# Two long attentions by chunks of 512 queries, with score matmuls issued as four column strips

### What is the reference?

```python
# attention 0 (not causal); b, n, H, HD = 1, 2048, 16, 8
scores = jnp.einsum('bhqd,bhkd->bhqk', q, k) / SCALING
att = jax.nn.softmax(scores, axis=-1)
out = jnp.einsum('bhal,bhlv->bhav', att, v)
...
# attention 1 (causal; B * T = 4 * 256 is replaced by one sequence of 2048)
scores = jnp.einsum('bqhd,bkhd->bhqk', q, k) * SCALE
scores = scores + causal_bias
attn = jax.nn.softmax(scores, axis=-1)
out = jnp.einsum('bhqk,bkhd->bqhd', attn, v)
```

### Which lines change?

- The units run by steps of a head's chunk of 512 neighbouring queries (64 steps of up to 16 key blocks); before, they ran by key block, over queries strided by tile.
- Each score matmul becomes four matmuls of 32 columns of stationary data, each writing 32 partitions of the same bank; so do the mask matmuls. The padding rows go.
- The four value matmuls of a group are now four key blocks of one chunk: each strip holds a partial sum. ScalarE copies the bank out at the end of a step, and GpSimd folds the four strips with two copies and two additions. In causal diagonal groups that open a step, three strips are first cleared by matmuls with zeros.
- Maxima are folded, split and turned for each step: VectorE folds, GpSimd splits, TensorE turns (bfloat16), ScalarE copies, SyncE loads three rows. They run ahead of the units by 0.375 of a head (0.62 if causal).
- The loops over heads are written out, and query and key stacks hold three heads in turn. The later division reads the queries in the new order.

```diff
+KROWS = ROWS + PARTS
 def attention_units(causal):
+    return [(h * NC + c, kb, max(0, kb - c * TPC) if causal else 0)
+            for h in range(H) for c in range(NC) for kb in range((c + 1) * TPC if causal else NT)]
...
+STACKS = 3
+PV_LAG = 4
+TURN_LAG = 8
+LEAD = (0.375, 0.62)
+
+def max_plan(units, mtiles, causal):
+    unit_work = np.array([(TPC - first) * P + CH for _, _, first in units], float)
+    tile_work = np.array([n + 80 for _, _, _, _, n in mtiles], float)
+    unit_at = (np.cumsum(unit_work) - unit_work) / unit_work.sum() * H
+    tile_end = np.cumsum(tile_work) / tile_work.sum() * H
...
+        while k < len(mtiles) and (tile_end[k] <= unit_at[u] + LEAD[causal] or mtiles[k][0] <= g):
+            now.append(k)
...
+            def split_max(g, folds):
...
+                nc.gpsimd.tensor_copy(m_cols[:, s, 0, :], neg_max[:, s, :]).then_inc(m_split, 1)
+                pool.wait_ge(m_split, 4 * g + 1)
+                nc.gpsimd.tensor_tensor(m_rest[:, :], neg_max[:, s, :], m_cols[:, s, 0, :],
+                                        ALU.subtract).then_inc(m_split, 1)
...
+            def fold_out(g, splits):
...
+                nc.gpsimd.tensor_copy(lower[0:64, :], outs[64:128, g % 2, :]).then_inc(halved, 1)
+                pool.wait_ge(halved, 3 * g + 1)
+                nc.gpsimd.tensor_tensor(halves[:, :], outs[0:64, g % 2, :], lower[:, :], ALU.add).then_inc(halved, 1)
+                pool.wait_ge(halved, 3 * g + 2)
+                nc.gpsimd.tensor_copy(lower[0:VW, :], halves[VW:2 * VW, :]).then_inc(halved, 1)
+                pool.wait_ge(halved, 3 * g + 3)
+                nc.gpsimd.tensor_tensor(mem.heads_out[VW * c:VW * (c + 1), h * CH:(h + 1) * CH],
+                                        halves[0:VW, :], lower[0:VW, :], ALU.add).then_inc(out_folded, 1)
...
+            quarters = [slice(r, r + VW) for r in range(0, P, VW)]
+            def max_tile(k):
...
-                    mm = nc.tensor.matmul(out[:, a:a + m],
-                                          QS[0:MROW, bass.ds(h * T + i * P, P)],
-                                          KS[0:MROW, bass.ds(h * T + (key0 + a), m)],
-                                          start=True, stop=not masked)
+                for r in quarters:
+                    mm = nc.tensor.matmul(out[r, 0:n], QS[0:ROWS, s, i * P + r.start:i * P + r.stop],
+                                          KS[0:ROWS, s, key0:key0 + n], start=True, stop=not masked)
+                if masked:
+                    for r in quarters:
+                        mm = nc.tensor.matmul(out[r, n - P:n], mem.ident_bf[:, r], mem.hide_later_keys[:, :],
                                               start=False, stop=True)
...
+            def exp_unit(u):
...
+                for r in quarters:
+                    mm = nc.tensor.matmul(out[r, 0:n], KS[0:KROWS, s, kb * P + r.start:kb * P + r.stop],
+                                          QS[0:KROWS, s, c * CH + first * P:(c + 1) * CH],
+                                          start=True, stop=not masked)
...
+            def pv(b):
...
+                    if units[four[-1]][2]:
+                        for j in range(1, TPC):
+                            nc.tensor.matmul(ps_out[VW * j:VW * (j + 1), :], none[:, :],
+                                             mem.ident_bf[:, :].unsqueeze(1).broadcast_to([P, TPC, P]),
+                                             start=True, stop=False, skip_group_check=True)
+                for j, u in enumerate(four):
+                    _, kb, first = units[u]
+                    cleared = opens and units[four[-1]][2] and j > 0
+                    mm = nc.tensor.matmul(ps_out[VW * j:VW * (j + 1), first * P:CH], v_head[:, h % 2, kb, :],
+                                          probs[:, b % PROB_SLOTS, j, first * P:CH],
+                                          start=opens and not cleared, stop=ends_step(b), skip_group_check=True)
...
+            def save(g):
+                act.wait_ge(pv_done, units_before[g + 1] // TPC)
+                if g >= 2:
+                    act.wait_ge(out_folded, g - 1)
+                nc.scalar.activation(outs[:, g % 2, :], ps_out[:, :], ACT.Copy).then_inc(out_taken, 1)
```

More of the change, by code:

```diff
@@ L81, in max_tiles @@
 def max_tiles(causal):
     tiles = []
[L84 to L89, removed]
-    return tiles
[L93 to L105, removed]
@@ L108, in max_schedule @@
[L108 to L136, removed]
@@ L139 @@
-TURN = -1
-MAX_KEYS = 512
+    for h in range(H):
+        for c in range(NC):
+            for j in range(TPC):
+                keys = (c * TPC + j + 1) * P if causal else T
+                for part, key0 in enumerate(range(0, keys, CH)):
+                    tiles.append((h * NC + c, j, part, key0, min(CH, keys - key0)))
+    return tiles
 MAX_SLOTS = 3
@@ L143 @@
 PROB_SLOTS = 3
-PACE = [(0.25, 3, 4), (0.25, 3, 4)]
+STACKS = 3
[7 more added lines that the diff above has]
+    tile_end = np.cumsum(tile_work) / tile_work.sum() * H
+    plan, k, items, turns = [], 0, 0, []
+    for u, (g, _, _) in enumerate(units):
+        now = []
+        while k < len(mtiles) and (tile_end[k] <= unit_at[u] + LEAD[causal] or mtiles[k][0] <= g):
+            now.append(k)
+            items, k = items + 1, k + 1
+            if k == len(mtiles) or mtiles[k][0] != mtiles[k - 1][0]:
+                turns.append((mtiles[k - 1][0], items + TURN_LAG))
+            if turns and items >= turns[0][1]:
+                now.append(-1 - turns.pop(0)[0])
+        while turns and (items >= turns[0][1] or turns[0][0] <= g):
+            now.append(-1 - turns.pop(0)[0])
+        items += 1
+        plan.append(now)
+    return plan
 def attention(nc, mem, name, causal):
@@ L155, in attention, with groups_after, ends_step @@
     mtiles = max_tiles(causal)
[L156 to L177, removed]
+    plan = max_plan(units, mtiles, causal)
+    NU, NG, STEPS = len(units), len(units) // TPC, H * NC
+    units_before = [sum(x[0] < g for x in units) for g in range(STEPS + 1)]
+    tiles_before = [sum(x[0] < g for x in mtiles) for g in range(STEPS + 1)]
+    unit_at, turn_at, count = [], {}, 0
+    for now in plan:
+        for k in now:
+            if k < 0:
+                turn_at[-1 - k] = count
+                count += 1
+        unit_at.append(count)
+        count += 1
+    def groups_after(u):
+        if u == NU - 1:
+            return [NG - 2, NG - 1]
+        return [(u - 3 - PV_LAG) // TPC] if u % TPC == 3 and u >= 3 + PV_LAG else []
+    def ends_step(b):
+        return b * TPC + TPC == units_before[units[b * TPC][0] + 1]
     with stage(nc, name) as (ctx, sem):
@@ L206, in attention @@
         max_folded = sem("max_folded")
-        split = sem("split")
-        m_ready = sem("m_ready")
-        m_loaded = sem("m_loaded")
+        m_split = sem("m_split")
+        m_loaded = [sem(f"m_loaded{s}") for s in range(2)]
         exp_scores = sem("exp_scores")
-        probs_ready = sem("probs_ready")
+        exp_taken = sem("exp_taken")
         pv_done = sem("pv_done")
         out_taken = sem("out_taken")
+        halved = sem("halved")
+        out_folded = sem("out_folded")
+        n_load = 2 * PARTS * 16
+        n_m = PARTS * 16
         block = ctx.enter_context(nc.Block())
@@ L218, in _, with load_rows @@
         def _(sp):
-            def load_rows(h, s):
-                rows = bass.ds(h * HD, HD)
+            def load_rows(h):
+                s, rows = h % STACKS, slice(h * HD, (h + 1) * HD)
                 for g in range(PARTS):
                     r = slice(g * PARTS * HD, (g + 1) * PARTS * HD)
-                    sp.dma_start(QS[r, bass.ds(h * T, T)], mem.q_parts_dram[g:g + 1, rows, :].broadcast_to(
+                    sp.dma_start(QS[r, s, :], mem.q_parts_dram[g:g + 1, rows, :].broadcast_to(
@@ L225, in load_rows @@
                         [PARTS, HD, T])).then_inc(loads[s], 16)
[L226 to L237, removed]
@@ L238, in _, with load_max @@
-            for s in range(2):
-                sp.wait_ge(loads[s], n_dma * (H // 2))
-                sp.sem_inc(heads_loaded, 1)
+                    sp.dma_start(KS[r, s, :], mem.k_parts_dram[:, rows, :]).then_inc(loads[s], 16)
+            def load_max(g):
+                h, c = divmod(g, NC)
+                sp.wait_ge(exp_taken, turn_at[g] + 1)
+                for part in range(PARTS):
+                    sp.dma_start(QS[ROWS + part:ROWS + part + 1, h % STACKS, c * CH:(c + 1) * CH].rearrange(
+                        "o (j p) -> o j p", p=P), m_rows[part * TPC:(part + 1) * TPC, g % 2, :]).then_inc(m_loaded[g % 2], 16)
@@ new lines, in _ @@
+            load_rows(0)
+            sp.dma_start(KS[ROWS:KROWS, :, :], mem.ones[0:PARTS, :].unsqueeze(1).broadcast_to(
+                [PARTS, STACKS, T])).then_inc(ones_set, 16)
+            load_rows(1)
+            for g in range(STEPS):
+                load_max(g)
+                h, c = divmod(g, NC)
+                if c == NC - 2 and h + 2 < H:
```

(213 more changed lines are left out.)

119 lines of the change are left out of this document (39 added, 80 removed).

### What did one profiled run look like?

One profiled execution on the slowest core, in us unless ns is written; L12 is line 12 of the kernel. 1 busy time (PEld: TensorE's weight loads), 2 busy tenths in 40 slices (PEclk: granted clock), 3 DMA queues, 4 the chain that ended last, 5 costly groups with the idle time before them and its releaser, 6 DMA issues. The chain is left out here.

```text
span 2088.9 us, 42262 instructions
## 1 busy us (share of the span) xinstructions
PE 1853.9 (89%) x12264; PEld 807.0 (39%) x12264; DVE 1468.4 (70%) x2946; ACT 1224.6 (59%) x2949; POOL 316.6 (15%) x366
## 2 busy tenths in 40 slices
PE   3799999999999999689977899665799999999888
PEld 1122222222222222346654566442234444344446
DVE  5888888888888885267755677646677877777232
ACT  2067676676766768457752777422466666666440
POOL 2000000000000000155532555400000000000010
PEclk9599999999999999879998999886899999999965
DMA  3311000000000000301100001005110000000100
GB/s 112 103 79 61 0 0 0 0 0 0 0 0 0 0 0 1 135 19 24 28 20 3 22 23 28 14 13 153 76 79 8 0 0 0 0 0 1 35 0 21
DMA packets 31605, 55.56 MB, mean 27 GB/s; under 512 B 13286, under 2 KB 16856, under 8 KB 31032
## 3 DMA queue, kind: packets, MB, share of 16 engines
q1 hardware_dynamic: 26732, 47.69, 6.9%
q10 hardware_dynamic: 1740, 6.69, 1.4%
q0 software_dynamic: 3072, 0.40, 0.1%
HBM read 35.75 MB, written 9.44 MB: 22 GB/s over the span
## 5 line engine op out<-in xcount | busy, mean ns | idle before, releaser
L376 ACT ACTIVATE mix_probs<-mix_ps_exp 128x512 f32<-128x512 f32 (+3 forms) x1952 | 859.5, 516 | 471.1 <-PE mix_ps_exp L304 368.0
L389 DVE TENSOR_REDUCE mix_part_max<-mix_ps_max 128x1 f32<-128x512 f32 (+3 forms) x1664 | 989.2, 652 | 203.1 <-PE mix_ps_max L284 116.2
L284 PE MATMUL mix_ps_max<-mix_KS,mix_QS 96*128 (+2 forms) x1664 | 628.6, 386 | 74.8 <-SPq L236 31.9
L304 PE MATMUL mix_ps_exp<-mix_QS,mix_KS 99*128 (+4 forms) x1952 | 603.4, 341 | 1.2 <-ACT mix_probs L376 0.8
L322 PE MATMUL mix_ps_out<-mix_probs,mix_v_head 128*32 128x512 f32 (+3 forms) x3904 | 463.0, 521 | 0.6 <-ACT mix_probs L376 0.5
L304 PEld LDWEIGHTS mix_ps_exp<-mix_QS,mix_KS 99*128 (+1 forms) x1952 | 178.1, 98 | 458.1 <-issue 255.4
L284 PEld LDWEIGHTS mix_ps_max<-mix_KS,mix_QS 96*128 (+1 forms) x1664 | 163.2, 98 | 296.8 <-DVE mix_part_max L389 126.6
L258 POOL DMA_DIRECT2D mix_QS<-mix_m_parts x96 | 47.0, 490 | 962.8 <-DVE mix_m_parts L407 959.6
L1059 ACT ACTIVATE local_probs<-local_ps_s,local_neg_max,local_inv_norm_q 128x128 f32<-128x128 f32 x256 | 113.3, 462 | 71.3 <-DVE local_neg_max L1126 71.3
L322 PEld LDWEIGHTS mix_ps_out<-mix_probs,mix_v_head 128*32 128x32 f32 x3904 | 79.9, 108 | 157.7 <-ACT mix_probs L376 123.8
L1093 DVE TENSOR_TENSOR local_straight_k<-local_ps_k,local_cos 128x512 f32<-128x512 f32 x32 | 22.1, 691 | 94.3 <-ACT local_squares_k L1019 94.3
(11 more groups left out here) (189 smaller groups left out, 1793.5 us busy)
## 6 DMA issues: line engine op xcount, KB each, us to landing
mix_QS<-q_parts SPq DMA_DIRECT2D x96, 96.0 KB
mix_KS<-k_parts SPq DMA_DIRECT2D x96, 96.0 KB
local_v_shift<-local_v SPq DMA_DIRECT2D x62, 128.0 KB, 2.2
q_parts<-proj_parts SPq DMA_DIRECT2D x6, 512.0 KB, 2.6
k_parts<-proj_parts SPq DMA_DIRECT2D x6, 512.0 KB, 2.6
mix_QS<-in_fill ACTq DMA_DIRECT2D x2, 1440.0 KB
mix_KS<-in_fill ACTq DMA_DIRECT2D x2, 1440.0 KB
mix_QS<-mix_m_parts POOLq DMA_DIRECT2D x96, 4.0 KB, 1.6
```

Source lines behind the costliest of these rows:

```text
L284: mm = nc.tensor.matmul(out[:, a:a + m], QS[0:MROW, bass.ds(h * T + i * P, P)], KS[0:MROW, bass.ds(h * T + (key0 + a), m)], start=True, st ...
L304: mm = nc.tensor.matmul(out[:, 0:n].rearrange("k (j p) -> k j p", p=P), KS[0:KROWS, bass.ds(h * T + kb * P, P)], queries[:, c, first:TPC, ...
L376: nc.scalar.activation(probs[:, pslot_of[b], c, first * P:CH], ps_exp[slot_of[u]][:, 0:(TPC - first) * P], ACT.Exp, scale=SCALE).then_inc( ...
L389: nc.vector.tensor_reduce(part_max[:, i, half:half + 1], ps_max[mslot_of[k]][:, 0:n], AX.X, ALU.max).then_inc(max_taken, 1)
```

### How long did it take before?

| | |
|---|---|
| time, median of 3 runs | 2088.29 us (2086.39 to 2090.24) |
| span of the profiled execution | 2088.9 us |
| TensorE matmuls busy, count | 1853.9 us (89%), 12264 |
| TensorE weight loads busy | 807.0 us (39%) |
| VectorE busy | 1468.4 us (70%) |
| ScalarE busy | 1224.6 us (59%) |
| GpSimd busy | 316.6 us (15%) |
| first attention: maximum tiles from, exponents from, end | 60.1, 110.3, 837 us |
| causal attention: from, end | 1435, 1960 us |

### What happened to the run time?

Run time stayed within half a per cent, up by 0.4%.

The changed kernel takes 2098.02 us (2096.51 to 2098.86) against 2089.25 us before, a ratio of 1.004 with a 95% interval of 1.0028 to 1.0053: 0.4% slower, little but clear of noise, where 1986 us was forecast. The profiled execution spans 2097.1 us. TensorE's matmul records went from 12264 to 23064 while its busy time fell from 1853.9 to 1759.2 us; GpSimd's rose from 316.6 to 849.7 us.

What follows compares the result with a forecast made beforehand. The prediction took both long attentions to be bound by TensorE, with VectorE next as a floor of 2.48 us a group; savings of 40 + 32 + 30 = 102 us gave 1986 us, range 1925 to 2140 us.

Steps and rivals of the forecast that it cites:

- a plain group of the first attention: Four units' matmuls in the first attention: 2.84 to 2.68 us a group, 256 groups saving about 40 us.
- the causal attention: Causal heads lose drains and 18 of 58 exponent units, gain mask strips and clearing matmuls: 30.0 to 28 us, about 32 us less.
- earlier starts: Opening of each attention: exponents start after 24 to 25 maximum tiles instead of 64 or 40, 15 us saved in each.
- The strips: Score matmuls on TensorE: if strips run beside each other as value matmuls do, a score still costs 0.22 us.
- the 0.28 us of a group: Rest of a 2.84 us group beyond 2.56 us of matmuls: lies in changing between full array and strips, and goes.
- Many small matmuls: Rival on TensorE: small tiled matmuls cost about 70 ns each, causal head 38 us instead of 30, near 2180 us; slower 0.32.
- the step that failed: GpSimd's additions, copies and split, some 5.5 us a step, fit 11 us steps but strain causal ones of 7 us.

### Why was the prediction wrong?

The forecast was 1986 us: 40 us from a plain group of the first attention (the maximum, exponent and value matmuls of four units) going from 2.84 to 2.68 us, 32 us from the causal attention, 30 us from earlier starts. The kernel came out at 2098.02 us against 2089.25 us: the first attention gained 6.0 us, the causal one lost 7.9 us, and each end lost some 4 us. The stated range, 1925 to 2140 us, holds the time by its width alone; nothing in the sum leads there.

**The main cause.** The gain was made and then spent on handing over the maxima. Before, a head's maxima were turned, split and loaded once, 16 times an attention; now 64 times. In the first attention a handover takes 5.9 us from VectorE's last reduction to the first matmul that may use it, through GpSimd, TensorE, ScalarE and a load. TensorE waits 33.7 + 45.9 = 80 us for it in the first attention and 59 us in the causal one, where it also loses clock. Letting the maxima run 0.75 instead of 0.375 of a head ahead, one number, took the first attention from 788.7 to 700.6 us and the kernel to 2009.91 us. With GpSimd's fold cut to one operation instead, which leaves out the sum of three strips, the causal attention fell from 532.6 to 457.8 us and the kernel to 1975.10 us. How much of that a kernel which keeps the sum can have was not tried.

**The strips: right.** The prediction put the 0.28 us of a group that its count of matmuls left open into the change between full array and strips, and held that it goes. It did, nearly: a group takes 2.62 us with strips, where the forecast took 2.68, and 2.56 without any loss. With whole matmuls put back, the value matmuls start 0.31 us after the last score instead of 0.22, and the next score 0.99 us after the value matmuls instead of 0.86: 0.22 us a group. With the strips alone put into the kernel before, it took 1991.79 us instead of 2091.02. TensorEngine Tiling (Array Packing) in the Trainium skill, section Key Properties, says that a change of tiling mode drains the engine and that tiles work independently; the 2.84 and 2.62 us agree.

**Many small matmuls: the rival was wrong.** The strongest way to slower was that a strip matmul costs about 70 ns, so that the kernel would take 2180 us. But four strips of 512 columns follow the last four after 0.22 us, as one whole matmul did, and with whole matmuls put back the changed kernel took 2145.56 us. The little that the kernel lost, it lost for another reason than this rival's.

**GpSimd: the step that failed.** The prediction compared GpSimd's work in a step, about 5.5 us, with the step's length, 11 or 7 us, and counted no cost. The work was sized well: a fold takes 3.8 us in four operations, a split 1.0 us. What it left out is that the split stands in the path to TensorE, and in GpSimd's program behind the folds that precede it. In the causal attention the short steps' folds come one behind the other, once a head; the split queued behind them begins 4.7 us after its maxima are ready, and TensorE idles up to 3.9 us. The prediction had no term for the length of the path in the first attention either, where GpSimd has time to spare: 80 us of waits there, 62 us in the causal one, and the fall of the clock behind these.

**The clock.** No term of the sum had it. After the causal stalls TensorE worked some 5 us at clock 0.50 (1.2 GHz), a mean of 0.91 over the stretch. When the fold was cut, the waits for maxima there fell from 62 to 19 us and TensorE's busy time from 450 to 419 us: of 75 us won, some 31 were slower work. TensorE: Matmul & The Clock Gate in the Trainium skill, section HAM oscillation, describes this, a matmul burst that starts cold after each wait; the trace agrees, with clock 0.50 after a stall of 3.85 us. Pauses of 0.7 us in the first attention left its clock at 0.99.

**The opening: right, but paid for elsewhere.** The forecast counted 15 us for each of the two earlier starts. In the first attention exponents start 18 us after the first maximum matmul instead of 50 us, in the causal one 13 us instead of 44; what this is worth by itself was not measured. The short lead that allows it is what leaves the handover too little work to hide behind: with twice the lead the kernel was 88 us faster.

### What carries over to other kernels?

When work is cut into shorter steps, count what is done once a step as a path with a length, not as busy time: add the latencies from producer to consumer, and compare them with the work that the queue holds in between. Put nothing long ahead of a short operation that another engine waits for; GpSimd, busy 56% of the causal stretch, was still 4.7 us late with a split. Where value matmuls already run as column strips, issuing the other matmuls as strips too is worth trying alone: here it took 4.7% off.

### What did the runs show of the hardware?

- In a steady row of matmuls, four bfloat16 strips of 32 columns by 512 take 0.22 us together, weight loads included, the same as one matmul over 128 columns. Going from such a whole matmul to float32 strips and back costs some 0.22 us more than staying with strips.
- A VectorE instruction can be held up by one on GpSimd: a cast of 128x4 numbers, 0.17 us elsewhere, took 0.89 us beside an addition of 32x512 numbers on GpSimd and ended 0.04 us after it. SBUF — State Buffer in the Trainium skill, section SBUF: two separate sides, says that the two share a pair of ports under an exclusive lock, which VectorE needs for some of its instructions, and that whichever comes later waits for the whole instruction of the other; this trace agrees.
- On GpSimd an addition of a constant to 32x512 numbers took 1.48 us, longer than an addition of two such tensors (1.27 us) and than a copy (0.60 us).
